# Reordering the own stages of a four-layer attention and expert kernel

### Which function is being tuned?

```python
x = x + _L0_xattn_ref(_layernorm(x), ctx_1024, ...)    # 16 heads of 8
x = x + _L0_ffn_ref(_layernorm(x), ...)                # 32 experts, top 4, capacity over all tokens
x = x + _L1_xattn_ref(_layernorm(x), ctx, ctx, mask, ...)   # biased, full mask
x = x + _L1_ffn_ref(_layernorm(x), ...)                # RMS norm, nearest of 8 experts
x = x + _L2_xattn_ref(_layernorm(x), ctx, ctx, keep, ...)   # rotary, causal
x = x + _L2_ffn_ref(_layernorm(x), ...)                # layer norm, quantise, ternary matmul
x = x + _L3_xattn_ref(_layernorm(x), ctx, keep, ...)
x = x + _L3_ffn_ref(_layernorm(x), ...)                # top 4 of 16 experts
```

### What was edited?

Seven (six in the third attention) of a half's eight maxima are taken ahead of its loop, and the last one or two in its first steps; in the second half of a1 they are taken during the loop of the first. The split of the maxima goes from five GpSimd instructions, each waiting for the one before, to four, of which the middle two do not wait for each other. The heads of half 0 are turned back between the two loops (at the change of halves) rather than in the first steps of the second loop, so its output projection follows in step 1. The turns of f1, f2 and f3 for half 0 move to steps 5 and 6 of the second loop, f2's multiply to step 7, and the third attention's turn stands ahead of the second half's output projection. New `warm` calls issue matmuls of the identity into a bank whose content isn't needed. Keys of the second attention move to banks 2 and 3. VectorE's and ScalarE's orders follow; GpSimd's order stays. The diff, cut:

```diff
@@ -1869,15 +1870,12 @@
         pool.wait_ge(own.max_read, PAIRS * self.order(t) + 4 * (s + 1))
         at_least(pool, h.mT_ready, 2 * self.n + s - 1)
         src = h.nmax[:, s, :]
-        for n in range(PARTS):
-            dst = h.nparts[:, s, 1 + 8 * n:9 + 8 * n]
-            i = pool.tensor_scalar(dst, src, 1.0, 1.0, ALU.mult, ALU.mult)
-            if n == PARTS - 1:
-                i.then_inc(h.nsplit, 1)
-            else:
-                chain(i)
-                chain(pool.tensor_tensor(h.nrest[:, :], src, dst, ALU.subtract))
-                src = h.nrest[:, :]
+        high, middle, low = (h.nparts[:, s, 1 + 8 * n:9 + 8 * n] for n in range(PARTS))
+        chain(pool.tensor_scalar(high, src, 1.0, 1.0, ALU.mult, ALU.mult))
+        pool.tensor_tensor(middle, src, high, ALU.subtract).then_inc(h.middle_made, 1)
+        chain(pool.tensor_tensor(h.nrest[:, :], src, high, ALU.subtract))
+        pool.wait_ge(h.middle_made, 2 * self.n + s + 1)
+        pool.tensor_tensor(low, h.nrest[:, :], middle, ALU.subtract).then_inc(h.nsplit, 1)
     def turn_max(self, pe, t, s):
@@ -1999,13 +1997,16 @@
             dve.wait_ge(h.bias_added, self.n + 1)
         chain(dve.tensor_tensor(h.x, h.x, h.work[:, P:2 * P], ALU.add))
+    def warm(self, pe, t, n):
+        bank = self.own.halves[t].values_bank
+        for _ in range(n):
+            pe.matmul(bank[:, :], self.c.identb[:, :],
+                      self.c.identb[:, :].unsqueeze(1).to_broadcast([P, CHUNK // P, P]), start=True, stop=True)
     def tensor_step(self, pe, t, g):
         self.scores(pe, t, g)
...
@@ -2490,50 +2492,76 @@
         keep_warm(c, pe, MAX1, HEAD_WARM)
         a1.turn(pe, 0)
         a1.query(pe, 0)
+        a1.turn(pe, 1)
+        a1.warm(pe, 0, 3)
+        a1.query(pe, 1)
+        a1.place(pe, 0, 0)
+        a1.place(pe, 0, 1)
+        a1.max_scores(pe, 0, 0)
+        a1.max_scores(pe, 0, 1)
+        a1.place(pe, 1, 0)
+        a1.max_scores(pe, 0, 2)
+        a1.place(pe, 1, 1)
+        a1.max_scores(pe, 0, 3)
         keys2.tensor_keys(pe)
         keys2.tensor_values(pe)
-        a1.place(pe, 0, 0)
-        a1.place(pe, 0, 1)
+        a1.max_scores(pe, 0, 4)
+        a1.max_scores(pe, 0, 5)
+        a1.turn_max(pe, 0, 0)
+        a1.warm(pe, 0, 2)
+        a1.max_scores(pe, 0, 6)
         pe.wait_ge(keys2.k_taken, 1 + keys2.rope)
         pe.wait_ge(keys2.v_copied, 1)
-        for g in range(5):
-            a1.max_scores(pe, 0, g)
-        a1.turn_max(pe, 0, 0)
-        def open_second(a, g):
+        def switch(a, m):
+            a.weigh(pe, 0, 3)
+            if m < 5:
+                a.max_scores(pe, 1, m)
+            a.turn_heads(pe, 0, 0)
+            if m < 6:
+                a.max_scores(pe, 1, m + (m < 5))
+                a.warm(pe, 1, 4)
+            a.turn_max(pe, 1, 0)
+            a.warm(pe, 1, 2)
+            if m < 7:
+                a.max_scores(pe, 1, 6)
+            a.turn_heads(pe, 0, 1)
+        def second_loop(a, g):
+            a.tensor_step(pe, 1, g)
             if g == 0:
-                a.turn(pe, 1)
+                a.max_scores(pe, 1, 7)
+                a.turn_out(pe, 0)
             if g == 1:
-                a.query(pe, 1)
+                a.project_out(pe, 0)
             if g == 2:
-                a.place(pe, 1, 0)
-            if g == 3:
-                a.place(pe, 1, 1)
-            if g >= 4:
-                a.max_scores(pe, 1, g - 4)
+                a.turn_max(pe, 1, 1)
         for g in range(PAIRS):
             a1.tensor_step(pe, 0, g)
-            open_second(a1, g)
+            if g == 0:
+                a1.max_scores(pe, 0, 7)
+            if g:
+                a1.max_scores(pe, 1, g - 1)
+            if g == 2:
+                a1.turn_max(pe, 0, 1)
         a1.weigh(pe, 0, 3)
-        a1.max_scores(pe, 1, 4)
+        a1.turn_heads(pe, 0, 0)
         a1.turn_max(pe, 1, 0)
+        a1.warm(pe, 1, 2)
+        a1.turn_heads(pe, 0, 1)
         for g in range(PAIRS):
-            a1.tensor_step(pe, 1, g)
-            if g < 2:
-                a1.turn_heads(pe, 0, g)
-            if g == 2:
-                a1.turn_out(pe, 0)
-            if g == 3:
-                a1.project_out(pe, 0)
-            if g == 7:
+            second_loop(a1, g)
+            if g == 5:
                 f1.turn(pe, 0)
+            if g == 6:
+                f1.score(pe, 0)
         a1.weigh(pe, 1, 3)
-        f1.score(pe, 0)
         for e in range(f1.E):
...
@@ -2559,90 +2587,103 @@
         for e in range(f1.E):
             f1.tensor_step(pe, 1, e)
+            if e == 1:
+                a2.turn(pe, 0)
             if e == 2:
-                a2.turn(pe, 0)
-            if e == 3:
                 a2.query(pe, 0)
-            if e == 5:
+            if e == 4:
                 a2.place(pe, 0, 0)
                 a2.place(pe, 0, 1)
                 pe.wait_ge(keys3.k_taken, 1)
                 pe.wait_ge(f2.divided, 1)
-            if e >= 6:
-                a2.max_scores(pe, 0, 2 * e - 12)
-                a2.max_scores(pe, 0, 2 * e - 11)
-        for e in range(f1.E - f1.LAG, f1.E):
-            f1.down(pe, 1, e)
-        a2.max_scores(pe, 0, 4)
+            if e >= 5:
+                a2.max_scores(pe, 0, 2 * e - 10)
+                a2.max_scores(pe, 0, 2 * e - 9)
+        f1.down(pe, 1, f1.E - 2)
         a2.turn_max(pe, 0, 0)
+        f1.down(pe, 1, f1.E - 1)
+        a2.max_scores(pe, 0, 6)
         for g in range(PAIRS):
...
+        switch(a2, 4)
         for g in range(PAIRS):
-            a2.tensor_step(pe, 1, g)
-            if g < 2:
-                a2.turn_heads(pe, 0, g)
-            if g == 2:
-                a2.turn_out(pe, 0)
-            if g == 3:
-                a2.project_out(pe, 0)
+            second_loop(a2, g)
+            if g == 6:
+                f2.turn(pe, 0)
+            if g == 7:
+                f2.multiply(pe, 0)
         a2.weigh(pe, 1, 3)
-        f2.turn(pe, 0)
         a2.turn_heads(pe, 1, 0)
         a2.turn_heads(pe, 1, 1)
-        f2.multiply(pe, 0)
+        a2.warm(pe, 1, 4)
+        a3.turn(pe, 0)
         a2.turn_out(pe, 1)
+        a3.query(pe, 0)
         a2.project_out(pe, 1)
-        a3.turn(pe, 0)
-        a3.query(pe, 0)
+        a2.warm(pe, 1, 5)
         a3.place(pe, 0, 0)
         a3.place(pe, 0, 1)
+        a3.warm(pe, 1, 2)
         for g in range(4):
             a3.max_scores(pe, 0, g)
+        a3.warm(pe, 0, 4)
+        a3.max_scores(pe, 0, 4)
+        a3.max_scores(pe, 0, 5)
+        a3.turn_max(pe, 0, 0)
+        a3.warm(pe, 0, 2)
         f2.turn(pe, 1)
-        a3.max_scores(pe, 0, 4)
-        a3.turn_max(pe, 0, 0)
         for g in range(PAIRS):
             a3.tensor_step(pe, 0, g)
             if g == 0:
                 f2.multiply(pe, 1)
+                a3.max_scores(pe, 0, 6)
+            if g == 1:
+                a3.max_scores(pe, 0, 7)
             if g == 2:
                 a3.turn(pe, 1)
             if g == 3:
+                a3.turn_max(pe, 0, 1)
                 a3.query(pe, 1)
             if g == 5:
                 a3.place(pe, 1, 0)
                 a3.place(pe, 1, 1)
             if g >= 6:
-                a3.max_scores(pe, 1, g - 6)
-        a3.weigh(pe, 0, 3)
-        for g in range(2, 5):
-            a3.max_scores(pe, 1, g)
-        a3.turn_max(pe, 1, 0)
+                a3.max_scores(pe, 1, 2 * g - 12)
+                a3.max_scores(pe, 1, 2 * g - 11)
+        switch(a3, 4)
         for g in range(PAIRS):
-            a3.tensor_step(pe, 1, g)
-            if g < 2:
-                a3.turn_heads(pe, 0, g)
-            if g == 2:
-                a3.turn_out(pe, 0)
-            if g == 3:
-                a3.project_out(pe, 0)
+            second_loop(a3, g)
+            if g == 5:
+                f3.turn(pe, 0)
             if g == 6:
-                f3.turn(pe, 0)
-            if g == 7:
                 f3.score(pe, 0)
         a3.weigh(pe, 1, 3)
...
@@ -2679,15 +2720,18 @@
     def _(act):
         act.activation(own.warm[:, 0:1], c.ones[:, 0:1], ACT.Exp)
         a1.copy_turned(act, 0)
+        a1.copy_turned(act, 1)
+        a1.stack(act, 0, 0)
+        a1.stack(act, 0, 1)
+        a1.stack(act, 1, 0)
+        a1.stack(act, 1, 1)
         keys2.scalar_keys(act)
...
@@ -2799,38 +2844,31 @@
         a1.normalise(dve, 0)
         a1.normalise(dve, 1)
         a1.split(chain, dve, 0)
-        for g in range(5):
+        a1.split(chain, dve, 1)
+        for g in range(7):
             a1.head_max(dve, 0, g)
-        def rest_of_maxima(a, t, g):
-            if g < 3:
-                a.head_max(dve, t, g + 5)
         for g in range(PAIRS):
-            rest_of_maxima(a1, 0, g)
-            if g == 1:
-                a1.split(chain, dve, 1)
-            if g >= 4:
-                a1.head_max(dve, 1, g - 4)
-        a1.head_max(dve, 1, 4)
-        for g in range(PAIRS):
-            rest_of_maxima(a1, 1, g)
-            if g < 2:
-                a1.take_heads(chain, dve, 0, g)
-            if g == 3:
```

(193 more changed lines are left out.)

### Where does the old version spend its time?

How to read it: one execution, slowest core, us unless ns; L and a number is a source line. 1 busy time by engine, 2 the same in 40 slices (tenths; PEclk the granted TensorE clock), 3 DMA queues, 4 the chain that set the end, 5 groups by cost and what they waited for, 6 DMA issues and landing times.

```text
span 449.4 us, 9197 instructions; the slowest of 8 cores (441.0 to 449.4 us)
## 1 busy us (share of the span) xinstructions
PE 377.7 (84%) x3262; PEld 281.4 (63%) x3262; DVE 244.5 (54%) x757; ACT 260.2 (58%) x602; POOL 158.2 (35%) x362
## 2 busy tenths in 40 slices
PE   4598999999889879999877889996765567999996
PEld 1475666666556435889754458884443345899996
DVE  5786777877687341795634335763546343432222
ACT  5177888888778846867532543343431344667663
POOL 8347447445421124599643430512122101000000
PEclk9599999999999999999987988998886695999999
DMA  5523645554655006301058920204000000000000
GB/s 163 123 80 98 177 116 171 144 133 153 171 139 193 1 15 210 142 31 42 2 90 244 345 74 1 71 1 187 3 1 0 1 1 1 1 1 1 9 1 6
DMA packets 39781, 37.60 MB, mean 84 GB/s; under 512 B 3717, under 2 KB 36664, under 8 KB 38712
## 3 DMA queue, kind: packets, MB, share of 16 engines
q1 hardware_dynamic: 39736, 37.01, 28.1%
HBM read 29.78 MB, written 7.21 MB: 82 GB/s over the span
## 4 chain that ended last, share of the span: by engine, by line
PE 33%; DVE 7%; POOL 4%; issue 3%; ACT 2%; DMA 1%; SPq 0%; POOLq 0%; DVEq 0%
PE bank L2236 9%; PE bank L2290 8%; DVE h_nmax L1862 3%; PE bank L1814 2%; PE bank L1945 2%; PE bank L1918 2%; PE bank L1847 2%; POOL h_nparts L1874 2%; POOL h_nrest L1879 1%; PE bank L1963 1%; PE bank L1846 1%; ACT qs L1895 1%; PE bank L1783 1%; POOL h_rstd L1715 1%; PE bank L1909 1%
## 5 line engine op out<-in xcount | busy, mean ns | idle before, releaser
L701 DVE TENSOR_REDUCE a_nmax<-bank 128x2 f32<-128x512 f32 x128 | 82.6, 687 | 27.8 <-PE bank L417 27.4
L636 ACT ACTIVATE a_probs<-bank 128x512 f32<-128x512 f32 x128 | 70.1, 609 | 13.3 <-PE bank L440 12.5
L1862 DVE TENSOR_REDUCE h_nmax<-bank 128x2 f32<-128x512 f32 (+1 forms) x48 | 30.0, 643 | 42.8 <-PE bank L1847 31.3
L2236 PE MATMUL bank<-xnT,expert_weights 128*128 128x128 f32 x384 | 52.5, 282 | 0.8 <-DVE xnT L2266 0.8
L417 PE MATMUL bank<-ks,qs 96*128 96x256 bf16 x256 | 49.5, 274 | 2.9 <-DMA ks<-a_k_dram 2.1
L440 PE MATMUL bank<-qs,ks 128*128 128x256 bf16 x256 | 48.8, 274 | 2.2 <-ACT qs L604 2.1
L2236 PEld LDWEIGHTS bank<-xnT,expert_weights 128*128 128x128 f32 x384 | 47.9, 197 | 1.5 <-DVE xnT L2266 1.0
L1929 ACT ACTIVATE own_probs<-bank 128x512 f32<-128x512 f32 (+1 forms) x48 | 26.5, 562 | 27.6 <-PE bank L1918 27.1
L458 PE MATMUL bank<-a_probs,vaug 128*32 128x256 f32 x512 | 34.3, 385 | 2.5 <-ACT a_probs L636 2.5
L440 PEld LDWEIGHTS bank<-qs,ks 128*128 128x128 bf16 x256 | 20.9, 97 | 18.0 <-ACT a_probs L636 7.8
L1296 PE MATMUL bank<-xnT,expert_weights 128*128 128x256 f32 x132 | 31.0, 384 | 0.6 <-ACT xnT L223 0.3
(11 more groups left out here) (331 smaller groups left out, 782.5 us busy)
## 6 DMA issues: line engine op xcount, KB each, us to landing
expert_weights<-in_f_weights SPq DMA_DIRECT2D x8, 1024.0 KB, 11.2
expert_weights<-in_f_weights SPq DMA_DIRECT2D x8, 792.0 KB, 6.4
ks<-a_k_dram SPq DMA_DIRECT2D x32, 96.0 KB, 3.9
expert_weights<-in_f_weights SPq DMA_DIRECT2D x4, 768.0 KB, 10.4
qs<-a_q_dram SPq DMA_DIRECT2D x14, 192.0 KB, 3.1
a_k_dram<-a_parts SPq DMA_DIRECT2D x8, 192.0 KB, 2.1
a_q_dram<-a_parts SPq DMA_DIRECT2D x7, 192.0 KB, 2.1
ks<-a_k_dram SPq DMA_DIRECT2D x6, 192.0 KB, 3.2
```

The source lines that it names most:

```text
L636: act.activation(probs[:, h % (2 * QUARTER), :], c.psum[SCB[(H * b + h) % len(SCB)]][:, :], ACT.Exp, scale=SCALE).then_inc(exp_done, 1)
L701: dve.tensor_reduce(nmax[:, h // 8, :, h % 8], c.psum[MAXB[h % 2]][:, :].rearrange("p (t k) -> p t k", t=2), AXX, ALU.max, negate=True).th ...
L1862: dve.tensor_reduce(h.nmax[:, g // 4, g % 4 * 2:g % 4 * 2 + 2], bank[:, 0:2 * width].rearrange("p (h k) -> p h k", h=2), AXX, ALU.max, neg ...
L2236: i = pe.matmul(bank[:, b * P:(b + 1) * P], self.w[:, e, b, :], h.xnT, start=True, stop=True)
```

### How fast was the old version?

| | us |
|---|---|
| time, median of 3 | 449.69 (448.88 to 452.71) |
| profiled execution, its own time | 451.11 |
| its span on the slowest core (core 1) | 449.4 |
| spans of the eight cores | 441.0 to 449.4 |
| TensorE busy | 377.7 (84%) |
| ScalarE busy | 260.2 (58%) |
| VectorE busy | 244.5 (54%) |
| GpSimd busy | 158.2 (35%) |

### What was expected?

From 225 us no engine is full; TensorE waits on short chains crossing the engines. Savings of 6 us each for maxima, heads and ternary stage sum to 18 us, giving 432 us, range 420 to 446.

### Did it help?

New time over old: 0.948, so faster.

The changed kernel takes 427.19 us (median, 426.07 to 428.34) against 450.47 us before: ratio 0.948, 95% interval 0.943 to 0.953. The profiled execution's slowest core spans 423.8 us, before 449.4 us.

A forecast was written before the change was run, and what follows sets the result against it.

The forecast's parts named there:

- Waits for the split maxima: TensorE waited 12.7 us, ten times, for score maxima until GpSimd had split them; about half, 6 us, forecast as saved.
- Heads turned ahead of the second loop: Turning heads before the second loop brings output and next stage's input forward: about 2 us in each of three loops, 6 us.
- 9 us of slack: First attention's second half: what the 14.1 us it held TensorE contain above its eight exponents on ScalarE, 4.5 us.
- The rival it named, turns that stall the loops: Turns inside loops precede their DVE and GpSimd chains; TensorE stalls 3 us in each of three loops, 452 us; slower 0.07.
- The ternary stage: Ternary half inside the second loop lets the third attention's turn come some 6 us earlier, against 7 us before 338.76 us.
- two slices at clock 0.6: Granted clock said to fall to 0.6 in the 19.1 us gap between second and third attention, so matmuls there are slow.
- The step that failed: Only about half of the 12.7 us maxima wait, 6 us, taken: each attention's first half still has few other things to do.
- The clock, not counted in the forecast: Warming matmuls take no time where a wait is longer; the clock they hold up was not counted.

### Why was the prediction right on the whole, and where it missed?

The forecast was 432 us, 18 us saved; measured were 427.19 us, 23.3 us saved, inside the range of 420 to 446 us.

**The main cause.** The new order of the work holds the gain, not the warming matmuls: with every one of them left out the changed kernel still takes 429.6 us, ratio 0.950, when the whole change measured 0.948. Warming put into the old order brought it to 0.976 only, though its mean clock (0.975 and 0.977 on the two dies) was then that of the changed kernel (0.978). No single move holds most. Half 1 of the first attention back inside the first loop cost 1.1% (0.959), about 5 us; that run also had four more warming matmuls and five instead of seven maxima ahead of that loop. Maxima and heads undone together cost 1.3% (0.961), about 6 us. With both of these undone and no warming, 0.965 remained.

**Waits for the split maxima: 6 us, about half of the 12.7 us, was forecast as saved.** They fell to 1.6 us, and to 3.0 us with the warming matmuls left out, so some of the fall is warming that runs inside these waits; on the old order warming alone brought the count to 6.5 us. The mechanism was right, the size too small. The shorter split has a part in it that no run took alone: a split took GpSimd 1.36 us before (237.84 to 239.20 us) and 0.94 us after (252.04 to 252.98 us), an estimate of up to 4.2 us over ten waits. And the direct price of that wait is not the price of late maxima. With five maxima ahead again the wait came back to 4.5 us only, yet the kernel took 438.4 us: the late maxima delayed half 0's output on VectorE and, on GpSimd, the last split with the root of f1's norm behind it, and the early turn of f1 then stalled TensorE 3.08 us, 1.17 us more than in the changed kernel. With heads and turns put back as well it took 434.2 us.

**Heads turned ahead of the second loop: 2 us in each of three loops was forecast.** The three stages did get shorter (a1's second loop by 2.6 us, a2's with the ternary stage by 8.0, a3's by 4.3), but not through the heads alone: with heads and turns back in the loops the kernel took 430.2 us, 3.0 us more, at a ratio of 0.952 whose interval overlaps the change's own. So 6 us was too much for this term. The stage around the ternary then lost 4.0 us and a1's second loop won 1.2 us: for a1 the early heads and turn together had the wrong sign. The forecast held its 6 us against 9 us of slack, but that was the slack of one loop and the 6 us a sum over three.

**The rival it named, turns that stall the loops,** does happen, at about a third of its price: 3 us in each of three loops was feared; f1's turn waited 1.91 us, f2's 1.18 us, f3's not at all. The chain to f1's turn on the changed kernel, from all engines' timeline:

```profile
252.04 0.21 POOL L1874 TENSOR_SCALAR h_nparts<-h_nmax 128x8 bf16<-128x8 f32 x1 [6.10 <-DVE h_nmax L1863]
...
252.88 0.18 DVE L1707 BATCH_NORM_AGGREGATE h_st<-h_moments 128x2 f32<-128x6 f32 x1
...
253.79 1.06 POOL L1028 TENSOR_SCALAR a_kmb<-a_km 1x256 bf16<-1x256 int32 x1
...
255.81 0.19 POOL L1713 TENSOR_SCALAR h_wide<-h_st 128x1 f32<-128x1 f32 x1
...
258.72 0.33 PE L1721 MATMUL bank<-ident,x 128*128 128x128 f32 x1 [1.91 <-DVE x L2127]
```

The moments (mean and variance of half 0's output) are ready at 253.06 us, but GpSimd, whose order stayed, first prepares the routers of f1 and f3 and the key mask, and starts the root (the inverse square root of f1's norm) at 255.81 us, 2.75 us later; TensorE waits 1.91 us for the turn. Part of what the early output gained was given back there. GpSimd had stood idle for 6.10 us just before, waiting for half 1's last maxima, whose split stands ahead of this preparation; no run moved the preparation into that wait.

**The ternary stage: 6 us was forecast.** From the last weighing of the second attention to the first scores of the third the time fell from 19.1 to 12.2 us, 6.9 us, and the third's turn moved 5.0 us nearer to the weighing. Without the warming matmuls it was 12.8 us on the slowest core. Right in place and nearly in size. One reading was loose: of the two slices at clock 0.6 the second, 348.3 to 359.5 us, lies mostly behind that stretch, which ends at 350.56 us.

**The step that failed: only half of the 12.7 us was taken, since "the first half of each attention still has few other things to do".** In the first attention this was wrong: half 1's turn, query and placing stood in the first loop, and the change put them into waits ahead of it. The first loop fell from 17.8 to 12.1 us, the second largest gain of any stage, and the forecast had no term for work taken out of a loop; the stretch ahead of it didn't grow (14.9 to 13.1 us), while TensorE was busy 12.43 us of it instead of 10.58. With that work back inside the loop is 16.0 us again, at full clock; 2.5 us of the 3.9 us are half 1's turn, query and placing, and some 1.0 us are four more warming matmuls that came back with them. From 17.8 to 16.0 us is the clock: the old order took 16.0 us as well with warming, and before the change on the one core (7) that had full clock there.

**Some of the match is luck.** The term for the heads was too large, the one for the maxima too small, and the work taken out of the first loop was in no term; that the sum came within 5 us is in part these misses cancelling.

**The clock, not counted in the forecast.** Leaving it out did no harm: on the new order the warming is worth 0.2% between the two ratios, within their intervals. On the old order it was worth 2.4%. The new order without warming had a higher clock than the old one (dies 0.953 and 0.961, before 0.931). How much of the order's gain comes by way of that clock was not separated.

**What stays open.** With maxima and heads undone and no warming, 3.5% of the 5.2% is still there. About 1.1% is what putting half 1 of the first attention back cost. What else is left of the change there is the order between second and third attention, the second attention's earlier work and its keys in other banks, f1's later choice and the shorter split; no run took these one by one.

### What carries over to other kernels?

When engines take hand-ordered work in turn, look in each loop for work of the next stage that TensorE has to do there, and move it into a wait that exists anyway: the first attention's first loop lost about 2.5 us of such work, and the stretch that took it in didn't grow. Parts of such a reorder lean on each other, so undoing one alone can cost more than undoing two (five maxima ahead of each loop again: 438.4 us; heads and turns back in the loops as well: 434.2 us; about half of the difference lies in the stages that the edits touch). A wait with warming matmuls in it is counted as shorter, so compare waits without them. After a chain is brought forward, check every in-order engine on it: the next wait here was GpSimd doing unhurried preparation ahead of a root.

### What did the hardware show that was not expected?

A wait on TensorE can be paid twice. On the changed kernel the longest one of the own stages, 3.58 us ahead of the third attention's second turn, is followed by 6.95 us (336.49 to 343.44) at a granted clock of 0.53: the 24 placing matmuls in it took 2.40 us, and 1.50 us at the start of the own stages, both from TensorE's timeline:

```profile
230.08 1.50 PE L1815 MATMUL bank<-h_parts,place 128*96 128x128 bf16 x24
...
336.49 0.48 PE L1721 MATMUL bank<-ident,xn 128*128 128x128 f32 x1 [3.58 <-DVE xn L1758]
...
341.20 2.40 PE L1815 MATMUL bank<-h_parts,place 128*96 128x128 bf16 x24
```

The whole loop's granted clock is 0.82, a mean of stretches at the two levels, 1.2 and 2.4 GHz. A shorter wait can go either way: behind the 1.91 us ahead of f1's turn on the changed kernel, core 0 stayed at full clock and ran the first attention's second loop in 11.5 us, while core 4, after the same wait, fell to a mean of 0.87 and took 12.7 us. The Trainium skill, page "TensorE: Matmul & The Clock Gate", section "Wait — 56ns, not 53.3ns?", puts 512 columns at 426.7 ns from start to start at the lower level and 215.7 ns at the higher. The traces agree: the first attention's first loop before had matmuls of 512 columns start 0.43 us apart (244.86 and 245.29 us), and the changed kernel has them 0.22 us apart (252.03 and 252.25 us).
